# Weights and keys read from DRAM already transposed, a post-norm split in two halves, and attention work re-ordered

### Which function is being tuned?

```python
# layer input x: [2, 8192, 1024] f32; H = 16 heads, window 256, q = k = v = x
s    = x + sliding_attn(x, x, x, 256)          # |i - j| <= 256, softmax, no scaling
y    = layernorm(s) * g1 + c1
ff   = relu(y @ W1 + b1) @ W2 + b2             # W1: [1024, 4096]
x    = layernorm(x + layernorm(y + ff) * g2 + c2)
# mixture of 8 experts, top 2 of softmax(x @ Wg.T + bg), done densely:
for e in range(8):
    gate, up = split(x @ w1[e].T, 2)           # w1[e]: [2048, 1024]
    out     += combine[:, e] * ((silu(gate) * up) @ w2[e].T)   # w2[e]: [1024, 1024]
x    = layernorm(x + out)
```

### Which lines change?

1. Attention: the keys in feature-major form are a DRAM input (x0f) and come by 8 DMAs; the transposes on PE and their copies are gone. In the loop over key tiles, the product with V (do_pv) stands behind the exponential and the mask product of the current tile, no longer ahead of them.
2. The layer norm behind the FFN is done in two parts of 8 tiles, each behind its half of the FFN and ahead of the barrier; before, it was done whole behind the barrier, while x0r was being loaded. x0r takes space that the FFN's buffers held, so its load stays behind the barrier.
3. Experts: w1 and w2 are DRAM inputs in transposed layout (w1tt, w2tt) and go by DMA straight into w1T (2 slots) and w2t (2 slots); the transposes of weights on PE, their copies on DVE and the waits for them are gone. An expert's two first w1 loads are issued ahead of the load of its combine weights (crep).

The diff, cut to its core:

```diff
+        self.x0f = dt("x0f", [D, HTOK], F32, kind="ExternalInput").ap()
...
+        self.m_x0fm = [self.gdma(
+            self.x0fm[:, fc, :],
+            bass.AP(self.x0f.tensor, fc * 128 * HTOK, [[HTOK, 128], [1, HTOK]]))
+            for fc in range(FC)]
...
-    def phase1_x0fm(self):
...
-                T = m - LAG
-                if 0 <= T < NT:
-                    do_pv(h, T)
...
                 mask_mark[gidx] = self.vop(
                     "tensor_mul", self.strb[:, slot, 0:w],
                     self.strb[:, slot, 0:w], self.msk[:, m, 0:w])
+                T = m - LAG
+                if 0 <= T < NT:
+                    do_pv(h, T)
...
-    def layernorm(self, gb=False):
+    def layernorm(self, gb=False, tiles=None):
...
+        tiles = list(range(NT)) if tiles is None else list(tiles)
...
+            self.waitd("vector", self.mg_tok)
+            self.layernorm(gb=True, tiles=range(8 * half, 8 * half + 8))
...
-            self.wait("gpsimd", self.sT, w1n_user.get(slot2, 0))
-            w1d = self.gdma(
-                self.w1n[:, slot2, :, :],
-                bass.AP(self.w1ep.tensor, (e * FC + g) * 128 * 2048,
+            self.wait("gpsimd", self.sT, w1slot_user.get(slot2, 0))
+            return self.gdma(
+                bass.AP(self.w1T, slot2 * 2048, [[2 * 2048, 128], [1, 2048]]),
+                bass.AP(self.w1tt.tensor, (e * FC + g) * 128 * 2048,
                         [[2048, 128], [1, 2048]]))
+
+        def stageA_units(pair, eidx, e, g, w1d, crep_d):
+            slot2 = g % 2
             self.waitd("tensor", w1d)
-            ev = {}
-            for sl in range(2):
-                tslot = 2 * slot2 + sl
-                self.wait("tensor", self.sT, w1slot_user.get(tslot, 0))
-                self.pbf_write_guard()
-                for kc in range(FC):
-                    ins = nc.tensor.transpose(
-                        self.pbf[:, 128 * kc:128 * kc + 128],
-                        self.w1n[:, slot2, sl, 128 * kc:128 * kc + 128],
-                        self.idb[:])
-                tm = self.tmark(ins)
-                if sl == 1:
-                    w1n_user[slot2] = tm
-                self.wait("vector", self.sT, tm)
-                ev[sl] = self.vop("tensor_copy",
-                    bass.AP(self.w1T, tslot * FC * 128,
-                            [[W1SLOTS * FC * 128, 128], [1, FC * 128]]),
-                    self.pbf[:, 0:1024])
-                self.pbf_rd = ev[sl]
-            return ev[1]
-
-        def stageA_units(pair, eidx, e, g, ev_up, crep_d):
-            slot2 = g % 2
             for tq in range(4):
                 qsl = tq % 2
-                self.wait("tensor", self.sV, ev_up)
                 self.wait("tensor", self.sS,
                           silu_mark.get((e, g, tq - 2), silu_mark.get(("prev", qsl), 0)))
                 self.wait("tensor", self.sV,
                           amul_mark.get((e, g, tq - 2), amul_mark.get(("prevu", qsl), 0)))
                 for hu in range(2):
                     hps = self.hg[qsl] if hu == 0 else self.hu[qsl]
-                    tslot = 2 * slot2 + hu
                     for kc in range(FC):
                         ins = nc.tensor.matmul(
                             hps[:],
-                            bass.AP(self.w1T, tslot * FC * 128 + 128 * kc,
-                                    [[W1SLOTS * FC * 128, 128], [1, 128]]),
+                            bass.AP(self.w1T, slot2 * 2048 + kc * 256 + hu * 128,
+                                    [[2 * 2048, 128], [1, 128]]),
                             self.ubf[:, kc, 512 * tq:512 * tq + 512],
                             start=(kc == 0), stop=(kc == FC - 1))
                 hm = self.tmark(ins)
                 hmm_mark[(e, g, tq)] = hm
-                w1slot_user[2 * slot2] = hm
-                w1slot_user[2 * slot2 + 1] = hm
+                w1slot_user[slot2] = hm
                 self.wait("scalar", self.sT, hm)
...
+                ev = {0: stageA_load(pair, eidx, e, 0)}
+                ev[1] = stageA_load(pair, eidx, e, 1)
                 self.waitd("gpsimd", self.m_cdram)
                 self.wait("gpsimd", self.sV, amul_mark.get(("ce", pair - 1, eidx), 0))
                 crep_d = self.gdma(
                     self.crep[:, eidx, :],
                     bass.AP(self.cdram.tensor, e * TOK, [[0, 128], [1, TOK]]))
-                ev = {0: stageA_load(pair, eidx, e, 0)}
                 for g in range(1, FC + 1):
-                    if g < FC:
+                    if 2 <= g < FC:
                         ev[g] = stageA_load(pair, eidx, e, g)
                     am = stageA_units(pair, eidx, e, g - 1, ev[g - 1], crep_d)
                 amul_mark[("ce", pair, eidx)] = am
@@ -664,34 +625,15 @@
             for half in range(2):
                 for dc in range(FC):
                     dsl = dc % 2
+                    w2toks = []
                     for eidx in range(2):
                         e = 2 * pair + eidx
-                        self.wait("gpsimd", self.sT, w2n_user.get(eidx, 0))
-                        w2d = self.gdma(
-                            self.w2n[:, eidx, :],
-                            bass.AP(self.w2e.tensor,
-                                    e * D * (DFFE // 2) + 128 * dc * (DFFE // 2),
-                                    [[DFFE // 2, 128], [1, DFFE // 2]]))
-                        self.waitd("tensor", w2d)
-                        self.pbf_write_guard()
-                        for jc in range(FC):
-                            ins = nc.tensor.transpose(
-                                self.pbf[:, 128 * jc:128 * jc + 128],
-                                self.w2n[:, eidx, 128 * jc:128 * jc + 128],
-                                self.idb[:])
-                        tm = self.tmark(ins)
-                        w2n_user[eidx] = tm
-                        self.wait("vector", self.sT, tm)
-                        self.wait("vector", self.sT, w2t_user.get(dsl, 0))
-                        ev = self.vop("tensor_copy",
-                                      self.w2t[:, dsl, eidx, :], self.pbf[:, 0:1024])
-                        self.pbf_rd = ev
-                        if eidx == 0:
-                            w2t_ev0 = ev
-                        else:
-                            w2t_ev1 = ev
-                    self.wait("tensor", self.sV, w2t_ev0)
-                    self.wait("tensor", self.sV, w2t_ev1)
+                        self.wait("gpsimd", self.sT, w2t_user.get(dsl, 0))
+                        w2toks.append(self.gdma(
+                            self.w2t[:, dsl, eidx, :],
+                            bass.AP(self.w2tt.tensor, (e * FC + dc) * 128 * 1024,
+                                    [[1024, 128], [1, 1024]])))
+                    self.waitd("tensor", w2toks)
                     self.wait("tensor", self.sV, a_ready)
                     self.wait("tensor", self.sS, ob_user)
...
-            self.phase1_x0fm()
+            self.wait("tensor", self.sV, self.m_ones)
+            self.waitd("tensor", self.m_x0fm)
             self.barrier()
...
-            self.waitd("vector", mg)
-            self.layernorm(gb=True)
...
-            self.w1n = r3("w1n", [128, 2, 2, D], BF16)
-            self.w1T = r3("w1T", [128, 4 * FC * 128], BF16)
-            self.w2n = r3("w2n", [128, 2, DFFE // 2], BF16)
+            self.w1T = r3("w1T", [128, 2 * 2048], BF16)
             self.w2t = r3("w2t", [128, 2, 2, 1024], BF16)
             self.sg = r3("sg", [128, 2, 512], BF16)
...
-    w1ep = np.ascontiguousarray(
-        w1e.reshape(NE, 2, 8, 128, D).transpose(0, 2, 3, 1, 4)).reshape(NE, FC, 128, 2048)
-    return {"W1p": W1p, "W2p": W2p, "w1ep": w1ep}
+    w1t = w1e.transpose(0, 2, 1).reshape(NE, FC, 128, 2, FC, 128)
+    w1tt = np.ascontiguousarray(w1t.transpose(0, 4, 2, 1, 3, 5)).reshape(NE, FC, 128, 2048)
+    w2t = w2e.transpose(0, 2, 1).reshape(NE, FC, 128, FC, 128)
+    w2tt = np.ascontiguousarray(w2t.transpose(0, 3, 2, 1, 4)).reshape(NE, FC, 128, 1024)
+    return {"W1p": W1p, "W2p": W2p, "w1tt": w1tt, "w2tt": w2tt}
...
+        "x0f": np.ascontiguousarray(x0.T),
```

More of the change, by code:

```diff
@@ L66, in __init__ @@
         self.bg = dt("bg", [NE], F32, kind="ExternalInput").ap()
-        self.w1ep = dt("w1ep", [NE, FC, 128, 2048], F32, kind="ExternalInput").ap()
+        self.w1tt = dt("w1tt", [NE, FC, 128, 2048], F32, kind="ExternalInput").ap()
         self.cdram = dt("cdram", [NE, TOK], BF16, kind="Internal").ap()
-        self.w2e = dt("w2e", [NE, D, DFFE // 2], F32, kind="ExternalInput").ap()
+        self.w2tt = dt("w2tt", [NE, FC, 128, 1024], F32, kind="ExternalInput").ap()
         self.out = dt("out", [TOK, D], F32, kind="ExternalOutput").ap()
@@ L233, in phase0_loads @@
         self.pbf_rd = self.m_params
-    def phase1_x0fm(self):
[L236 to L242, removed]
-                self.pbf_write_guard()
[L244 to L249, removed]
-                        ins = nc.tensor.transpose(
```

(29 more changed lines are left out.)

### What did one profiled run look like?

One profiled execution on the slowest core, in us unless ns is written; L12 is line 12 of the kernel. 1 busy time (PEld: TensorE's weight loads), 2 busy tenths in 40 slices (PEclk: granted clock), 3 DMA queues, 4 the chain that ended last, 5 costly groups with the idle time before them and its releaser, 6 DMA issues.

```text
span 4012.2 us, 38207 instructions; the slowest of 8 cores (4001.8 to 4012.2 us)
## 1 busy us (share of the span) xinstructions
PE 2730.9 (68%) x13658; PEld 1294.5 (32%) x13658; DVE 1161.6 (29%) x2123; ACT 510.8 (13%) x745; POOL 142.9 (4%) x274
## 2 busy tenths in 40 slices
PE   0566666239999802388877788777888777888771
PEld 0333333124444301234333343333343333443330
DVE  0344444650000185333211233211333111332114
ACT  0233333102112000011100111000111000111000
POOL 1000000000000000000000000000000000000000
PEclk9999999999999955599977899877999777998775
DMA  7000000013434210111122211122111222121222
GB/s 181 1 1 1 1 1 1 1 21 63 74 63 84 59 68 0 27 37 28 22 32 32 42 37 27 22 32 42 37 32 22 31 30 45 32 37 16 32 32 84
DMA packets 48680, 143.35 MB, mean 36 GB/s; under 512 B 4792, under 2 KB 7520, under 8 KB 46448
## 3 DMA queue, kind: packets, MB, share of 16 engines
q0 software_dynamic: 38656, 110.25, 16.5%
q1 hardware_dynamic: 9840, 30.66, 2.4%
HBM read 238.48 MB, written 8.42 MB: 62 GB/s over the span
## 4 chain that ended last, share of the span: by engine, by line
PE 63%; DVE 21%; issue 7%; ACT 4%; SPq 2%; DVEq 1%; DMA 1%; ACTq 0%; POOL 0%; POOLq 0%
PE ob L701 15%; PE hg L618 12%; PE hu L618 11%; DVE x0s L127 8%; PE hb L478 6%; PE hb L449 5%; PE ppv L292 3%; PE pbf L678 3%; DVE bn L127 2%; DVE w2t L127 2%; DVE strb L127 2%; PE ps L347 2%; SPq L139 2%; ACT osb L131 2%; PE pbf L590 1%
## 5 line engine op out<-in xcount | busy, mean ns | idle before, releaser
L701 PE MATMUL ob<-a,w2t 128*128 128x512 bf16 x2048 | 620.5, 477 | 64.8 <-DVE w2t L127 64.8
L618 PE MATMUL hg<-ubf,w1T 128*128 128x512 bf16 x2048 | 513.1, 396 | 0.2 <-DVE a L127 0.2
L618 PE MATMUL hu<-ubf,w1T 128*128 128x512 bf16 x2048 | 495.7, 386 | 0.0
L127 DVE TENSOR_TENSOR x0s<-pbf,x0s 128x1024 f32<-128x1024 bf16 x80 | 98.0, 1225 | 1232.5 <-PE pbf L719 765.7
L701 PEld LDWEIGHTS ob<-a,w2t 128*128 128x128 bf16 x2048 | 235.4, 117 | 433.2 <-issue 302.8
L127 DVE TENSOR_TENSOR sg<-sg,crep 128x512 bf16<-128x512 bf16 x256 | 108.8, 425 | 688.5 <-ACT sg L131 688.5
L618 PEld LDWEIGHTS hu<-ubf,w1T 128*128 128x128 bf16 x2048 | 204.7, 100 | 257.0 <-issue 27.0
L618 PEld LDWEIGHTS hg<-ubf,w1T 128*128 128x128 bf16 x2048 | 204.1, 101 | 243.7 <-issue 26.6
L131 ACT ACTIVATE sg<-hg 128x512 bf16<-128x512 f32 x256 | 152.9, 597 | 1008.9 <-PE hu L618 1002.6
L292 PE MATMUL ppv<-strb,x0tm 128*65 128x128 bf16 x1280 | 184.5, 308 | 138.5 <-DVE strb L127 137.4
L131 ACT ACTIVATE strb<-ps 128x640 bf16<-128x640 f32 (+4 forms) x320 | 191.2, 597 | 412.9 <-PE ps L347 408.1
(11 more groups left out here) (72 smaller groups left out, 1489.5 us busy)
## 6 DMA issues: line engine op xcount, KB each, us to landing
w1n<-w1ep POOLq DMA_DIRECT2D x64, 512.0 KB, 5.1
w2n<-w2e POOLq DMA_DIRECT2D x128, 256.0 KB, 3.9
w1buf<-W1p POOLq DMA_DIRECT2D x32, 512.0 KB, 5.1
w2buf<-W2p POOLq DMA_DIRECT2D x16, 1024.0 KB, 8.3
x0s<-x SPq DMA_DIRECT2D x1, 8192.0 KB
x0r<-x SPq DMA_DIRECT2D x1, 8192.0 KB, 28.3
out<-x0s SPq DMA_DIRECT2D x1, 8192.0 KB, 25.8
x0tm<-x0p POOLq DMA_DIRECT2D x20, 260.0 KB, 39.4
```

The costliest lines, as they stand in the source:

```text
L127: return self.vmark(getattr(self.nc.vector, name)(*args, **kw))
L618: ins = nc.tensor.matmul(hps[:], bass.AP(self.w1T, tslot * FC * 128 + 128 * kc, [[W1SLOTS * FC * 128, 128], [1, 128]]), self.ubf[:, kc, 51 ...
L701: ins = nc.tensor.matmul(self.ob[:, 512 * nb:512 * nb + 512], self.w2t[:, dsl, eidx, 128 * jc:128 * jc + 128], self.a[:, eidx, jc, 1024 * ...
```

### How fast was the old version?

| | |
|---|---|
| time, median of 2 runs | 4012.64 us (4012.31 to 4012.98) |
| profiled execution: its own time, span of its slowest core | 4013.18 us, 4012.2 us |
| busy share of the span: PE, PEld, DVE, ACT, POOL | 68%, 32%, 29%, 13%, 4% |
| copies of the keys into x0fm (40 of 0.42 us) | from 84.9 to 139.4 us |
| attention, its key matmuls | 140.4 to 746.1 us |
| FFN, DVE idle in most of it | about 900 to 1396 us |
| layer norm behind the FFN, on DVE alone | from 1397 us: 16 tiles of 1.9 us, then 16 of 3.6 us |
| experts | about 1676 to 3941 us |
| PE waiting in attention for DVE's mask product (strb) | 137.4 us in 131 waits |
| DMA, issue to landing (median): w1n 512 KB, w2n 256 KB, x0r 8192 KB | 5.1, 3.9, 28.3 us |
| granted clock of PE, mean of core 5 | 0.871 |

### Faster or slower?

The kernel now needs 21.1% less time.

| | before | after |
|---|---|---|
| time of the slowest core, median | 4012.6 us | 3172.9 us (11 runs) |
| ratio, 95% interval | 1 | 0.789 (0.786 to 0.792) |
| profiled execution: time, span of core 5 | 4013.2, 4012.2 us | 3170.7, 3169.6 us |
| PE busy, share of the span | 2730.9 us, 68% | 2298.9 us, 73% |
| DVE busy | 1161.6 us | 967.8 us |

Some executions of each kernel were disturbed (one die at a lower clock and a longer time): the ratio, the profiles and the single times of experiments leave them out, while the medians 3172.9 us here and 3211.2 us of the last experiment have them in and would be 3172.2 and 3209.8 us without.

What follows compares the result with a forecast made beforehand. The prediction took PE's queue to bound the experts, over half of the span. Its terms: 4012 - 525 - 245 + 15 - 25 - 40 - 5 = about 3190 us, 8 times in 10 between 3110 and 3280.

Steps and rivals of the forecast that it cites:

- the clock would stay up: Stage B: full clock with gaps of about 2.0 us; if it still dropped, chunks of about 11 us, 3320 us in all.
- Stage B's term: Experts' product with w2: without weight transposes, 64 chunks save 8.3 us each, about 525 us.
- The forecast of 8.9 us for a new chunk: Stage B: 6.9 us of matmuls plus 2.0 us of eviction and flip, in place of 17.2 us.
- Stage A's term: Experts' product with w1: two experts take about 225 us at the FFN's pace in place of 287, 245 us saved.
- 15 given back: Experts: late crep loads and waits at expert borders may cost 15 us of the saving.
- Attention: New order takes DVE's chain out of PE's wait once in four tiles, delays eviction of V's product: 40 us saved.
- The key transposes: 55 us of key copies go, against some 25 to 30 us of added load: 25 us saved.
- The split norm: Norm behind the FFN: hides 45 us, uncovers x0r's 28 us, holds ACT's relus some 9 us: 5 us saved.
- the prediction had allowed 9: Split norm: holding up ACT's relus was to cost some 9 us.

Runs made afterwards that it cites:

- the last experiment: The new kernel with only the attention's old order back, the product with V ahead of the exponential and the mask product: 3211.2 us.

### Why was the prediction right?

The forecast was 3190 us, and 3172.9 us was measured. In the experts, stage A is the product of an expert with w1, in groups of 64 matmuls, and stage B the product with w2, in 64 chunks of 32 matmuls.

**The main cause.** Single-buffered weight transposes stood in line with the expert matmuls: PE transposed eight blocks, waited for DVE to copy them, and did so twice per chunk, behind the eviction and the flip of the output. With stage B's weight path of before put back alone the new kernel went from 3172.9 to 3681.1 us, with stage A's alone to 3445.6 us. These two, 508 and 273 us, are 781 of the 840 us gained, if they may be added; no run had both back. The attention's order put back alone cost 38 us. The last 20 us or so were not isolated by a run.

**How stage B's 491 us come together.** The profiles before and after account for them, in what PE did and waited for:

- 168 us from the matmuls themselves (busy 620.5 us before, 452.5 after), the same 2048 matmuls at a higher clock;
- 108 us from PE's weight transposes (busy, part of it at the lower clock);
- 221 us from waits: 93.5 of transposes for the output addition, 72.5 of transposes for the copy ahead, 64.8 of matmuls for the last copy, less 9.4 of matmuls for the last product of stage A, which is new.

That makes 497, since it counts also the transposes ahead of a pair's first chunk, which stand outside the 491. The transposes as work were the small part: sixteen matmuls of their size per chunk, added without a wait, cost 57 us in all.

**The clock.** The prediction took it that the clock would stay up once the gaps shrank to some 2 us, because the FFN's second product has such gaps at full clock. That was right: stage B's granted clock went from 0.74 to 1.00. The margin was small: one gap of 2.8 us, in stage A, was followed by 5 us at a granted clock of 0.66. Two runs show what lowers the clock. With PE made to wait 5.7 us for DVE between chunks and no weight transposes, the first dozen matmuls of each chunk ran at 0.50 and the kernel took 3690.9 us. With a stretch of nearly the same length between chunks (7.3 us in place of 7.7) filled by small matmuls, the clock was 1.00 and the kernel took 3514.0 us. So idleness of PE lowered it, and not the time between two bursts of large matmuls or the load of eight cores. This fits what the Trainium skill says on its page "TensorE: Matmul & The Clock Gate", section "What's actually happening": the throttled state is the default, and activity releases it. The traces agree (0.50 behind the idle gap, 1.00 later within the same burst of matmuls).

**Stage B's term was slightly too large** (525 forecast, 491 measured). It took the 17.2 us of one chunk for all 64; the mean spacing was (2797.37 - 2543.14) / 15 = 16.95 us in one pair, and the last chunk of a pair ends with its matmuls, what follows belonging to the next stretch. The forecast of 8.9 us for a new chunk was met (8.94).

**Stage A's term was too small** (245, less 15 given back; measured 277). It scaled the groups and left out the borders. From stage B to the next stage A, four tiles had to be transposed and copied before, and the first matmul came 10.3 us behind the last chunk (2807.2 to 2817.5); now it comes 1.9 us behind it (2356.2 to 2358.1). Three such borders are 25 us. From stage A to stage B it was 4.7 us (2538.4 to 2543.1) and is 2.3 (2212.6 to 2214.9), which is 10 us in four pairs. And the late combine weights cost less than the 15 us allowed: DVE waited 20.8 us for them in four places, but PE waited only 7.5 us in all for DVE, and lost some 2 us more to the lower clock behind the longest of these waits.

**Attention: right in size and mechanism** (40 forecast, 37.3 by the traces). The forecast was that moving the product with V behind the mask product shortens PE's wait for that and lengthens its wait for the eviction. With the old order put back alone, the kernel took 38 us more. In the new order PE's wait for the mask product is 57.5 us shorter and its wait for the eviction of V's product 23.1 us longer.

**The key transposes: right** (25 forecast, 24.8). The 55 us in which the keys were transposed and copied went, and 5.2 MB of loads were added. The last thing that PE waited for ahead of attention is in both traces a small bias load (b2n) behind the other loads; it landed at 112.1 us in place of 81.4, and the DMA share up to the first key matmul was 0.94 in place of 0.55. This is read from the traces and was not isolated by a run.

**The split norm brought next to nothing, as expected** (5 forecast, 0.9 measured). Half of the norm behind the FFN, 45 us, is hidden now, and two new waits of 11.7 and 30.4 us ate that. This is read from the traces and was not isolated by a run. The timeline and the waits after, in order of time:

```profile
1108.83 0.21 ACT L132 ACTIVATE inv<-stats 128x8 f32<-128x8 f32 x1 [17.94 <-DVE negm L128]
1109.13 2.32 ACT L132 ACTIVATE hsb<-hb,b1s 128x1024 bf16<-128x1024 f32 x2
...
1110.39 25.77 PE L430 MATMUL hb<-ybf,w1buf 128*128 128x512 bf16 x108 [11.74 <-ACT hsb L132]
```

```profile
DVE x0s L128 <- DMA x0r<-x: 30.4, 1, 30.4
```

ACT stood 17.9 us in the norm's square root, waiting for DVE's statistics, with the relus of the FFN's next half behind it in its queue; PE, with two accumulators full, idled for 11.7 us (the prediction had allowed 9) and then began at a clock of 0.50. And the load of x0r (the copy of x for the residual addition), covered by the whole norm before, now stands bare: DVE waits 30.4 us for it.

**One term was missing:** 10 us ahead of the experts, of which the larger part is that the first w1 tiles no longer pass four rounds of transposing and copying (7 us, from 1682.65 to 1689.53 us, before). The rest is that their load no longer stands behind that of crep: PE waited 8.4 us for it in place of 11.7.

The forecast came out 17 us from the median because the misses in what is saved (stage B -34, stage A +47, split norm -4, ahead of the experts +10, attention -3, tail +2) largely cancel. The mechanisms were right; that the sum is so close is partly luck.

### What carries over to other kernels?

A preparation step on PE that hands its output to another engine through one buffer costs its round trips, and beyond them the clock of the matmuls behind it; count both, and look at the granted clock stage by stage, not at its mean. To forecast a stage without its gaps, look in the same trace for another stage with the rhythm that will be left, and take its duration and its clock. Work moved to an idle engine's slack still sits in the queue of every engine it calls: one small operation on ACT that waits for DVE held up PE for 12 us.

### What was not expected of the hardware?

- A gap of 7.7 us without weight transposes and one of 7.5 us in which PE was busy for 2.65 us had nearly the same effect: both left the next dozen matmuls at 0.50 for about 5 us. The busy third of the gap did not keep the clock up. Behind the gaps of 2.0 us between the new kernel's chunks, and of 2.3 us ahead of each stage B, it stayed at 1.00; behind one of 2.8 us in stage A it did not (0.66 for 5 us).
- In the profiled execution all eight cores show a granted clock of 1.00 in windows of stage A and of stage B between 1860 and 2570 us. In stage A (2360 to 2570 us) PE was busy for 99% of the time on each of them, with 6.92 / 32 = 0.216 us for each matmul on core 5.
- The w2 loads, nearly twice as dense in time as before (DMA share of stage B 0.37 in place of 0.22), took 5.1 us to land in place of 3.9, with no matmul waiting for them. With pauses between the chunks (DMA share 0.20) the same loads took 4.3 us.
